# A two-layer gated cross-attention and mixture-of-experts kernel: the second layer's expert gates put on the hidden activations, with the experts summed in PSUM, and a step order of its own for the last batch

## The chip, the cores and the metric

The kernel runs on one core of a Trainium2 chip. The metric is the device time of one execution in microseconds (us). Before the change three runs gave 727.52, 727.86 and 729.48 us, so a median of 727.86 us.

## The reference, cut to what matters

There are four batches of 256 tokens with 128 channels. Each goes through two layers, and each layer is an attention part and a feed-forward part, both with a residual and a gate. The change touches the feed-forward part of the second layer only:

```python
x = x + jnp.tanh(g_xattn[1]) * _L1_xattn_ref(_layernorm(x, axis=-1), ctx_512, ctx_512, ...)
x = x + jnp.tanh(g_ffn[1]) * _L1_ffn_ref(_layernorm(x, axis=-1), ...)

def _L1_ffn_ref(x, gate_W, W1, b1, W2, b2, Ws1, bs1, Ws2, bs2, route_scale):
    B, S, D, E, H, K = (4, 256, 128, 8, 64, 2)
    scores = jax.nn.sigmoid(x @ gate_W) * route_scale
    topk_scores, topk_idx = jax.lax.top_k(scores, K)
    topk_w = topk_scores / topk_scores.sum(-1, keepdims=True)
    onehot = jax.nn.one_hot(topk_idx, E, dtype=x.dtype)
    gate_full = jnp.einsum('bsk,bske->bse', topk_w, onehot)
    h = jax.nn.gelu(jnp.einsum('bsd,edh->bseh', x, W1) + b1, approximate=False)
    y = jnp.einsum('bseh,ehd->bsed', h, W2) + b2
    expert_out = jnp.einsum('bse,bsed->bsd', gate_full, y)
    shared = jax.nn.gelu(x @ Ws1 + bs1, approximate=False) @ Ws2 + bs2
    return expert_out + shared
```

All eight experts (64 hidden units each) are computed for every token, and the gate of an expert is zero where it is not among the token's best two. A gate is a number per token and expert, so it may be put on the expert's output or on its hidden activations.

## The kernel before, in words

The program has eight phases. A phase is the attention of one batch in one layer: phases 0 and 1 are layer 0 of batches 0 and 1, phases 2 and 3 layer 1 of the same two, phases 4 and 5 layer 0 of batches 2 and 3, phases 6 and 7 layer 1 of those. A phase of layer 0 has self- and cross-attention, one of layer 1 has cross-attention only. An attention is cut into cycles of one key tile (128 keys) and eight heads: TensorE (PE) makes the scores (line 1272, four 32-row tiles of the array at once), ScalarE (ACT) takes the exponential of three quarters of them and then of the last quarter (line 749), and PE multiplies them with the values (line 1303, four 32-column tiles at once). The scores of a cycle are written over those of the cycle before, so they wait for its three-quarter exponential.

All other work is cut into named side steps. During phase F the side steps finish the batch of phase F-1 (projection, layer norm, feed-forward) and prepare phase F+1 (its keys, queries, values and shifts). `side_slots` spreads the list of a phase evenly over the phase's units; a cycle has two units, the even one with the scores and the odd one with the values, and a step stands behind its unit on every engine. So the place of a step follows from how many steps the list has. All engines run their queues in order. The side steps on PE write to two PSUM banks in turn, `spare0` and `spare1`; each use waits until the reader of the use before the last one has freed the bank (`spare_take`, `spare_free`).

The feed-forward part of layer 1 stands in the lists `RESTART` (phases 3 and 4, where a layer-0 phase is prepared beside it) and `FINISH` (phase 7 and the epilogue, where nothing is left to prepare). The epilogue comes after the last attention, so nothing runs beside it. Its steps before the change are:

- `xT_ffn`: the normalised tokens are transposed (line 1356) and copied to `xT` (line 1132).
- `hidden` 0 and 1: the first expert layer, four experts each (line 1484, full array); VectorE (DVE) adds the bias and copies to SBUF (lines 1213 and 1214). `hidden` 2: the shared expert's first layer (line 1488) and the router (line 1363); DVE copies both (lines 1217 and 1218).
- `gelu`: ACT takes the router's exponential (line 817), loads the table of Gelu, and applies Gelu to all eight experts at once (line 819) and to the shared one (line 820). DVE does the routing in a chain of small instructions that ends in `combine` (lines 1063 to 1026).
- `gateT`: PE turns `combine` (line 1492) so that the gates stand as extra rows beside the shared activations (they carry the second biases).
- `expert1` 0 to 3: two experts each in the second layer. A matmul contracts over 64 hidden units, in half of the array's rows (line 1499), and gives one expert's output for 128 tokens; DVE scales it by the expert's gate and adds it up in SBUF (lines 1074 and 1076), two instructions an expert.
- `shared`: the shared expert with the second biases (line 1503); DVE adds it (line 1237) and adds the gated sum to the residual (line 1240). The result goes out by DMA (lines 681 and 683).

In `RESTART` the steps `bound`, `count` and `shift` stand between the expert steps. In `shift` PE and DVE load a flag and branch (`exact_max` and `choose_shift`); the branch body is not run here.

## Time and profile before

| | us |
|---|---|
| three runs | 727.52, 727.86, 729.48 |
| the profiled execution's time | 728.57 |
| its span, first to last instruction | 726.6 |
| PE busy | 602.6 (83%) |
| ACT busy | 504.0 (69%) |
| DVE busy | 352.2 (48%) |
| mean granted TensorE clock | 0.936 of full speed |

The span is the time between the first and the last instruction; the 2 us between it and the execution's time lie around them.
### The profile page before, as it was taken

What the parts mean: (1) busy time and instruction counts of PE and PEld (TensorE: products, weight loads), DVE (VectorE), ACT (ScalarE), POOL (GpSimd) and SP (SyncE); (2) the same over time, 40 slices, a digit from 0 to 9 for tenths busy, and PEclk for the clock granted to TensorE, in tenths of its full rate; (3) what the DMA queues carried; (4) which work ended last, traced back from release to release, by engine and by line L of the source; (5) the groups of instructions that cost most, each with busy time, mean ns of one, the idle gap of its engine ahead of it and who ended that gap; (6) DMA issues with size and microseconds to landing.
All of it is one profiled execution on the core that took longest, in us unless ns stands there. A gap on an engine that the chain in (4) does not pass through costs nothing. (4 is left out here: it accounts for less than half of the span.)

```text
span 726.6 us, 16235 instructions
## 1 busy us (share of the span) xinstructions
PE 602.6 (83%) x6711; PEld 333.8 (46%) x6711; DVE 352.2 (48%) x1071; ACT 504.0 (69%) x610; POOL 11.6 (2%) x32
## 2 busy tenths in 40 slices
PE   2758896899989998798887978899978999778755
PEld 1434452456535554344443445456634565334334
DVE  6542360565515754447534574267532675213355
ACT  2429885766798558798576884876678756898821
POOL 3000000000000000000000000000000000000000
PEclk9979997999999999899889997999999999999975
DMA  5365131003020030120401012000300011100000
GB/s 179 82 216 150 52 112 60 2 1 131 8 63 1 2 137 33 24 81 2 143 15 53 30 48 95 9 1 2 136 33 2 1 75 63 34 2 1 2 7 7
DMA packets 30173, 38.11 MB, mean 52 GB/s; under 512 B 10408, under 2 KB 26374, under 8 KB 30086
## 3 DMA queue, kind: packets, MB, share of 16 engines
q1 hardware_dynamic: 29510, 35.30, 14.7%
q0 software_dynamic: 576, 1.57, 0.6%
q8 instruction: 63, 1.03, 0.6%
q14 instruction: 24, 0.20, 0.1%
HBM read 6.77 MB, written 0.52 MB: 10 GB/s over the span
## 5 line engine op out<-in xcount | busy, mean ns | idle before, releaser
L749 ACT ACTIVATE probs<-score_ps 128x1536 f32<-128x1536 f32 (+1 forms) x448 | 432.4, 1012 | 135.2 <-PE score_ps L1272 112.1
L1303 PE MATMUL acc<-probs,vo 128*9 128x256 f32 (+1 forms) x3328 | 231.1, 394 | 20.4 <-ACT probs L749 10.3
L1272 PE MATMUL score_ps<-qo,ko 32*128 32x256 f32 (+1 forms) x1664 | 109.6, 338 | 41.8 <-ACT probs L749 32.3
L1303 PEld LDWEIGHTS acc<-probs,vo 128*9 128x9 f32 (+1 forms) x3328 | 72.9, 91 | 113.9 <-issue 39.3
L1272 PEld LDWEIGHTS score_ps<-qo,ko 32*128 32x128 f32 (+1 forms) x1664 | 64.8, 189 | 113.2 <-ACT probs L749 76.8
L1473 PE MATMUL spare<-xT,w13T 128*128 128x256 f32 x256 | 71.8, 404 | 5.3 <-DVE y L1074 3.3
L992 DVE STREAM_TRANSPOSE turned<-acc 128x512 f32<-128x512 f32 x24 | 17.2, 716 | 97.6 <-PE acc L1303 93.2
L1473 PEld LDWEIGHTS spare<-xT,w13T 128*128 128x128 f32 x256 | 43.5, 189 | 27.4 <-issue 9.0
L1076 DVE SCALAR_TENSOR_TENSOR y<-spare,combine,y 128x128 f32<-128x128 f32 x112 | 34.0, 346 | 22.2 <-PE spare L1499 14.6
L1478 PE MATMUL spare<-w2T,hidT 128*128 128x128 f32 x256 | 36.4, 285 | 2.0 <-DVE hidT L1204 1.8
L814 ACT ACTIVATE q_sign<-spare 128x512 f32<-128x512 f32 x32 | 19.0, 595 | 26.2 <-PE spare L1473 26.2
L1478 PEld LDWEIGHTS spare<-w2T,hidT 128*128 128x128 f32 x256 | 31.5, 191 | 10.1 <-issue 4.3
L1198 DVE SCALAR_TENSOR_TENSOR hidT<-q_sign,spare 128x512 f32<-128x512 f32 x32 | 22.0, 686 | 26.3 <-ACT q_sign L814 25.1
L1443 PE MATMUL spare<-w_cv,cxT 128*128 128x128 f32 (+1 forms) x208 | 33.2, 302 | 0.4 <-ACT vo L799 0.4
L1204 DVE SCALAR_TENSOR_TENSOR hidT<-hidT,spare 128x512 f32<-128x512 f32 x32 | 22.0, 687 | 23.1 <-PE spare L1473 22.2
L1443 PEld LDWEIGHTS spare<-w_cv,cxT 128*128 128x128 f32 (+1 forms) x208 | 27.1, 202 | 11.3 <-issue 9.6
L789 ACT ACTIVATE kf<-spare,qk_b 128x512 f32<-128x512 f32 (+1 forms) x32 | 18.7, 602 | 9.7 <-PE spare L1439 9.6
L1499 PE MATMUL spare<-wf,hidT 64*128 64x128 f32 x128 | 22.3, 341 | 1.1 <-issue 0.7
L1439 PE MATMUL spare<-cxT,w_ck 128*128 128x512 f32 (+1 forms) x64 | 20.6, 422 | 2.3 <-issue 1.7
L799 ACT ACTIVATE vo<-spare 128x512 f32<-128x512 f32 (+1 forms) x32 | 16.5, 515 | 8.5 <-PE spare L1443 7.5
L1499 PEld LDWEIGHTS spare<-wf,hidT 64*128 64x128 f32 x128 | 19.1, 239 | 4.1 <-issue 3.3
L1146 DVE TENSOR_TENSOR cxT<-spare,cxT 64x512 fp32r<-64x512 f32 (+2 forms) x20 | 9.8, 489 | 20.2 <-ACT cxT L779 19.5
(183 smaller groups left out, 509.2 us busy)
## 6 DMA issues: line engine op xcount, KB each, us to landing
ko<-kp_cross SPq DMA_DIRECT2D x26, 800.5 KB, 5.5
raw<-in_L_ffn_w_weight SPq DMA_DIRECT2D x12, 256.0 KB, 3.0
qo<-qp_cross SPq DMA_DIRECT2D x24, 128.0 KB, 2.1
cx<-in_ctx SPq DMA_DIRECT2D x4, 384.0 KB
qo_self<-qp_self SPq DMA_DIRECT2D x12, 128.0 KB, 2.3
ko_self<-kp_self POOLq DMA_DIRECT2D x12, 128.0 KB, 2.6
qo<-zeros SPq DMA_DIRECT2D x8, 128.0 KB, 2.2
xs<-in_x SPq DMA_DIRECT2D x4, 128.0 KB, 3.1
```

The lines of the kernel that those rows point to most:

```text
L749: act.activation(dst, src, ACT.Exp, scale=SCALE).then_inc(probs_ready, 1)
L814: act.activation(gate_tanh, ps[:], ACT.Tanh, scale=0.5).then_inc(tanh_ready, 1)
L1076: ins = dve.scalar_tensor_tensor(ffn[lane][:, t, :], src, combine[:, t, e:e + 1], ffn[lane][:, t, :], ALU.mult, ALU.add)
L1198: spare_free(dve.scalar_tensor_tensor(hidT[:, i % 2, :, :].rearrange("p c t -> p (c t)"), gate_tanh, 1.0, ps[:], ALU.add, ALU.mult), use)
L1204: spare_free(dve.scalar_tensor_tensor(hid, hid, 0.5, ps[:], ALU.mult, ALU.mult), use)
L1272: mm = pe.matmul(score_ps[0:keys, at:at + nq], k_op[rows, PAIR * g + n, kt * P:kt * P + keys], q_op[rows, PAIR * g + n, q0:T], start=(n == ...
L1303: mm = pe.matmul(acc[32 * i:32 * i + D + 1, T * n + q0:T * n + T], v_op[0:keys, kt, h, :], probs[0:keys, k % PROBS, at:at + nq], start=(kt ...
L1439: mm = pe.matmul(ps[:, 0:c1 - c0], ck_w[layer_of(F + 1)][:, n, :], cxT[lane][:, c0:c1], start=(n == 0), stop=(n == 1))
L1443: mm = pe.matmul(ps[0:rows, n * C:n * C + C], cxT[lane][:, kt * P:kt * P + rows].bitcast(F32), cv_w[layer_of(F + 1)][:], start=True, stop= ...
L1473: mm = pe.matmul(ps[:, n * T:n * T + T], w13T[:, 4 * i + 2 * (kind == "up") + n, :], xT[:], start=True, stop=True, skip_group_check=True)
L1478: mm = pe.matmul(ps[:, t * C:t * C + C], hidT[:, i % 2, n, t * P:t * P + P], w2T[:, 2 * i + n, :], start=(n == 0), stop=(n == 1), skip_gro ...
L1499: mm = pe.matmul(ps[:, n * T + t * C:n * T + t * C + C], gelu[rows, c, t * P:t * P + P], wf2[rows, c, :], start=True, stop=True, skip_grou ...
```

## The change

The gates are put on the hidden activations instead of the outputs. A new step `gated` 0 and 1 spreads them: a matmul of one column of `combine`, repeated 64 times as the stationary operand, with the identity gives an expert's gate for 128 tokens on 64 partitions (two experts fill the 128 partitions). DVE multiplies the Gelu'd activations in place by that PSUM tile. Then `expert1` has two steps, one for each 128 tokens: four matmuls contract over two experts each (128 rows), a fifth is the shared expert with the second biases, and all five add up in PSUM. One DVE instruction for each half scales the sum by the layer's gate and adds the residual. The step `shared` is gone.

So the list `EXPERTS1` has four steps instead of five, and in `RESTART` and `FINISH` every step behind the first few moves by up to a unit. The epilogue gets its own list `AT_END`: `hidden` 2 comes first, then the router's work, `hidden` 0 and 1; there ACT reads `hidden` from PSUM and applies Gelu with the bias itself, in place of DVE's copies.

```diff
-EXPERTS1 = [("expert1", k) for k in range(E // 2)] + [("shared", 0)]
+EXPERTS1 = [("gated", 0), ("gated", 1), ("expert1", 0), ("expert1", 1)]
...
+AT_END = ([("yT", 0), ("project", 0)] + LN_FFN + [("xT_ffn", 0), ("hidden", 2), ("gelu", 0), ("hidden", 0), ("hidden", 1),
+          ("gateT", 0)] + EXPERTS1)
...
-        return FINISH
+        return FINISH if F < EPILOGUE else AT_END
...
+                elif kind == "hidden" and F == EPILOGUE and i < 2:
+
+                    ps = spare_wait(act, use)
+                    act.activation(gelu[:, 2 * i, :], ps[:, 0:T], ACT.Gelu, bias=ffn_b[:, 2 * i:2 * i + 1])
+                    ins = act.activation(gelu[:, 2 * i + 1, :], ps[:, T:2 * T], ACT.Gelu,
+                                         bias=ffn_b[:, 2 * i + 1:2 * i + 2])
+                    spare_free(ins, use)
+                    if i == 1:
+                        spare_read(act, use)
+                        act.sem_inc(gelu_ready, 1)
+                elif kind == "gelu" and F == EPILOGUE:
+                    act.wait_ge(z_ready, F)
+                    act.activation(ez[:], logits[:], ACT.Exp, scale=-1.0).then_inc(ez_ready, 1)
+                    shared = (F, "hidden", 2)
+                    ps = spare_wait(act, shared)
+                    spare_free(act.activation(sharedT[0:HID, :], ps[0:HID, 0:T], ACT.Gelu, bias=ffn_b[0:HID, 4:5]), shared)
...
+                elif kind == "hidden" and F == EPILOGUE:
+                    if i == 2:
+                        ps = spare_wait(dve, use)
+                        link(dve.tensor_copy(logits[:], ps[:, T:T + TT * E].rearrange("p (t e) -> p t e", t=TT)))
+                        dve.sem_inc(z_ready, 1)
...
+                elif kind == "gated":
+                    ps = spare_wait(dve, use)
+                    dve.wait_ge(gelu_ready, batch_of(F - 1) + 1)
+                    own = gelu[:, 2 * i:2 * i + 2, :]
+                    spare_free(dve.tensor_tensor(own, own, ps[:].rearrange("p (c t) -> p c t", t=T), ALU.mult), use)
                 elif kind == "expert1":
                     ps = spare_wait(dve, use)
-                    e = 4 * (i // 2) + i % 2
-                    add_expert(lane, e, ps[:, 0:T], i == 0, None)
-                    add_expert(lane, e + 2, ps[:, T:2 * T], False, use)
...
+                    spare_free(dve.scalar_tensor_tensor(ffn[lane][:, i, :], ps[:, 0:C], gates[:, 3:4], res[:, i, :],
+                                                        ALU.mult, ALU.add), use)
...
-                elif kind == "gateT":
+                elif kind in ("gateT", "gated"):
                     pe.wait_ge(combine_ready, F)
                 elif kind == "expert1":
                     pe.wait_ge(gelu_ready, batch_of(F - 1) + 1)
-                elif kind == "shared":
-                    spare_read(pe, (F, "gateT", 0))
+                    for done in (("gateT", 0), ("gated", 0), ("gated", 1)):
+                        spare_read(pe, (F,) + done)
...
+                elif kind == "gated":
+                    for n in range(2):
+                        for t in range(TT):
+                            at = n * T + t * P
+                            for half in range(2):
+                                e = 2 * (2 * i + n) + half
+                                mm = pe.matmul(ps[HID * half:HID * half + HID, at:at + P],
+                                               combine[:, t, e:e + 1].to_broadcast([P, HID]), ident[:],
+                                               start=True, stop=True, skip_group_check=True)
                 elif kind == "expert1":
...
+                    tokens = slice(i * P, i * P + P)
+                    for c in range(E // 2):
+                        pe.matmul(ps[:, 0:C], gelu[:, c, tokens], wf2[:, c, :], start=(c == 0), stop=False,
+                                  skip_group_check=True)
+                    mm = pe.matmul(ps[:, 0:C], sharedT[:, tokens], ws2[:], start=False, stop=True,
+                                   skip_group_check=True)
```

The order of PE's instructions in the epilogue, first before the change, from the transpose of the tokens to the end (`wf` is the weight of either expert layer, `ws` that of the shared expert, `hidT` holds the activations, `xn` the shared ones with the gate rows):

```order
L1356 MATMUL spare<-ident,xn 128x128 x2
L1484 MATMUL spare<-xT,wf 128x256 x4
L1488 MATMUL spare<-xT,ws 64x256
L1363 MATMUL spare<-router_w,xT 128x8 x2
L1492 MATMUL spare<-ident,combine 9x128 x2
L1499 MATMUL spare<-wf,hidT 128x128 x16
L1503 MATMUL spare<-ws,xn 128x128 x2
```

And after the change, in the same place (line 1356 is now 1380, 1484 is 1508, 1488 is 1512, 1363 is 1387, 1492 is 1516):

```order
L1380 MATMUL spare<-ident,xn 128x128 x2
L1512 MATMUL spare<-xT,ws 64x256
L1387 MATMUL spare<-router_w,xT 128x8 x2
L1508 MATMUL spare<-xT,wf 128x256 x4
L1516 MATMUL spare<-ident,combine 9x128 x2
L1523 MATMUL spare<-ident,combine 64x128 x16
L1529 MATMUL spare<-wf,hidT 128x128 x4
L1531 MATMUL spare<-ws,xn 128x128
L1529 MATMUL spare<-wf,hidT 128x128 x4
L1531 MATMUL spare<-ws,xn 128x128
```

The shared expert and the router moved ahead of the first expert layer; 16 matmuls that spread the gates are new; of the second layer's 18 matmuls ten are left.

PE at the start of phase 4, before the change (`L1434` transposes the next batch's context, `L1272` with `L1281` are the scores of self-attention, `L1303` the values):

```order
L1434 MATMUL spare<-ident,cx 128x128 x4
L1272 MATMUL score_ps<-qo_self,ko_self 128x128 x8
L1281 MATMUL score_ps<-later_bf,ident_bf 128x256 x4
L1303 MATMUL acc<-probs,vo_self 9x256 x8
L1434 MATMUL spare<-ident,cx 128x128 x2
L1434 MATMUL spare<-ident,cx 64x65
L1272 MATMUL score_ps<-qo_self,ko_self 128x256 x8
L1281 MATMUL score_ps<-later_bf,ident_bf 128x2x128 x4
L1303 MATMUL acc<-probs,vo_self 9x128 x8
```

And after the change (1434 is now 1458, 1272 is 1296, 1281 is 1305, 1303 is 1327):

```order
L1458 MATMUL spare<-ident,cx 128x128 x4
L1296 MATMUL score_ps<-qo_self,ko_self 128x128 x8
L1305 MATMUL score_ps<-later_bf,ident_bf 128x256 x4
L1327 MATMUL acc<-probs,vo_self 9x256 x8
L1296 MATMUL score_ps<-qo_self,ko_self 128x256 x8
L1305 MATMUL score_ps<-later_bf,ident_bf 128x2x128 x4
L1458 MATMUL spare<-ident,cx 128x128 x2
L1458 MATMUL spare<-ident,cx 64x65
L1327 MATMUL acc<-probs,vo_self 9x128 x8
```

The second part of the context's transposes stands one unit later, behind the next cycle's scores.

PE at the second expert layer of phase 4, after the change (`L1487` is the count of `bound`):

```order
L1296 MATMUL score_ps<-qo,ko 128x256 x8
L1523 MATMUL spare<-ident,combine 64x128 x8
L1327 MATMUL acc<-probs,vo 9x256 x8
L1296 MATMUL score_ps<-qo,ko 128x256 x8
L1487 MATMUL spare<-ones,safe 1x1 x2
L1327 MATMUL acc<-probs,vo 9x256 x8
L1523 MATMUL spare<-ident,combine 64x128 x8
L1296 MATMUL score_ps<-qo,ko 128x256 x8
L1529 MATMUL spare<-wf,hidT 128x128 x4
L1531 MATMUL spare<-ws,xn 128x128
L1327 MATMUL acc<-probs,vo 9x256 x8
```

Between the second `gated` step and the first `expert1` step only the scores of one cycle stand; before the change the `expert1` steps waited for DVE only to free their PSUM bank.

## Rows read from the trace of the kernel before

**Rows 1.** The page: span, and busy time of each engine

```profile
span 726.6 us, 16235 instructions
PE 602.6 (83%) x6711; PEld 333.8 (46%) x6711; DVE 352.2 (48%) x1071; ACT 504.0 (69%) x610; POOL 11.6 (2%) x32
```

**Rows 2.** Chain of waits, phase 7 without side work: start us, us, what

```profile
640.51 0.56 PE score_ps L1272 x7
641.07 1.45 ACT probs L749
```

**Rows 3.** Timeline, an expert cycle of phase 7: start us, us, engine, line, instruction, count

```profile
685.15 0.51 PE L1272 MATMUL score_ps<-qo,ko 32*128 32x256 f32 x8
685.59 1.16 PE L1499 MATMUL spare<-wf,hidT 64*128 64x128 f32 x8
686.67 1.05 PE L1303 MATMUL acc<-probs,vo 128*9 128x256 f32 x16
687.65 0.51 PE L1272 MATMUL score_ps<-qo,ko 32*128 32x256 f32 x8
```

**Rows 4.** Timeline of the epilogue; in brackets idle time before, and what ended it

```profile
705.25 3.75 PE L1484 MATMUL spare<-xT,wf 128*128 128x256 f32 x8 [0.63 <-issue]
...
708.93 0.70 PE L1488 MATMUL spare<-xT,ws 128*64 128x256 f32 x2
...
709.56 0.61 PE L1363 MATMUL spare<-router_w,xT 128*128 128x8 f32 x4
710.21 0.48 DVE L1217 TENSOR_SCALAR raw<-spare,late_b 64x256 f32<-64x256 f32 x1 [0.30 <-PE spare L1363]
...
710.99 0.21 ACT L817 ACTIVATE ez<-logits 128x16 f32<-128x16 f32 x1 [15.90 <-DVEq L1223]
711.22 1.28 ACT L819 ACT_TABLE_LOAD   x1
...
713.48 0.40 ACT L820 ACTIVATE xn<-raw 64x256 f32<-64x256 f32 x1
...
714.18 0.18 DVE L1026 TENSOR_TENSOR combine<-e_rank,red_r 128x16 f32<-128x16 f32 x1
714.41 0.59 PE L1492 MATMUL spare<-ident,combine 128*9 128x128 f32 x2 [4.24 <-DVE combine L1026]
...
714.94 3.09 PE L1499 MATMUL spare<-wf,hidT 64*128 64x128 f32 x16
...
718.45 3.39 PE L1499 MATMUL spare<-wf,hidT 64*128 64x128 f32 x16 [0.42 <-DVE y L1076]
...
723.81 0.49 DVE L1240 SCALAR_TENSOR_TENSOR y<-y,gates,xs 128x256 f32<-128x256 f32 x1
```

**Rows 5.** Stretches of the epilogue: PE, PEld, DVE, ACT, POOL busy (instructions), then PEclk

```profile
704.00:709.00 5.00, 4.37 (x11) 2.81 (x12) 1.30 (x3) 0.00 (x0) 0.00 (x0) 0.50 0.00 0
709.00:712.00 3.00, 1.18 (x6) 0.70 (x6) 2.06 (x7) 0.99 (x2) 0.00 (x0) 0.99 0.00 0
716.00:720.00 4.00, 3.58 (x21) 3.32 (x22) 2.44 (x8) 0.00 (x0) 0.00 (x0) 0.50 0.00 0
```

**Rows 6.** Page, group of line 1204; and timeline, one ACT instruction with a bias

```profile
L1204 DVE SCALAR_TENSOR_TENSOR hidT<-hidT,spare 128x512 f32<-128x512 f32 x32 | 22.0, 687 | 23.1 <-PE spare L1473 22.2
...
557.22 0.72 ACT L789 ACTIVATE kf<-spare,qk_b 128x512 f32<-128x512 f32 x1
```

**Rows 7.** Timeline, start of phase 4

```profile
378.04 0.50 PE L1434 MATMUL spare<-ident,cx 128*128 128x128 f32 x3
378.47 0.51 PE L1272 MATMUL score_ps<-qo_self,ko_self 32*128 32x256 f32 x8
...
383.95 0.44 PE L1356 MATMUL spare<-ident,xn 128*128 128x128 f32 x2 [2.00 <-DVE xn L876]
```

**Rows 8.** Timeline, phase 4 behind the branch of the step shift

```profile
447.23 0.80 PE L1272 MATMUL score_ps<-qo,ko 32*128 32x256 f32 x8 [3.23 <-issue]
...
447.96 2.07 PE L1499 MATMUL spare<-wf,hidT 64*128 64x128 f32 x8
```

More of the change, by code:

```diff
@@ L223 @@
 SPARE_KINDS = ("biases", "turn", "ctxT", "keys", "values", "project", "bound", "count", "xT_attn", "qk_self", "v_self",
-               "q_cross", "xT_ffn", "router0", "gate", "up", "expert", "hidden", "gateT", "expert1", "shared")
+               "q_cross", "xT_ffn", "router0", "gate", "up", "expert", "hidden", "gateT", "gated", "expert1")
 SPARE_PLACE = {}
@@ L1418, in side @@
                     pe.wait_ge(gelu_ready, batch_of(F - 1) + 1)
-                elif kind == "shared":
-                    spare_read(pe, (F, "gateT", 0))
+                    for done in (("gateT", 0), ("gated", 0), ("gated", 1)):
+                        spare_read(pe, (F,) + done)
                 ps = spare_take(pe, use)
@@ L1492, in side @@
                         mm = pe.transpose(ps[0:E + 1, t * P:t * P + P], combine[:, t, :], ident[:])
[L1493 to L1504 removed]
+                elif kind == "gated":
+                    for n in range(2):
+                        for t in range(TT):
+                            at = n * T + t * P
[4 more added lines that the diff above has]
+                                               start=True, stop=True, skip_group_check=True)
+                elif kind == "expert1":
+                    tokens = slice(i * P, i * P + P)
[4 more added lines that the diff above has]
+                                   skip_group_check=True)
                 spare_done(mm, use)
```

19 lines of the change are left out of this document (3 added, 16 removed).

## The prediction, made before the change was timed

> **What bounds the kernel now.** I read the page first. PE is busy for 83% of the span and ACT for 69% [rows 1], but no engine bounds the whole program, so I read the chain of waits next, and then the timeline of the stretches that the change touches. Three kinds of stretch matter.
>
> A bare attention cycle, without side work, lasts 2.05 us: 0.56 from the scores to the exponential, 1.45 for the exponential of three quarters, and 0.04 until the next scores [rows 2]. ACT sets this pace. With an expert step in it the cycle lasts 2.50 us, and PE sets the pace: 0.44 for the scores, 1.08 for the step and 0.98 for the values, each read from start to start [rows 3]. So 2.05 - 0.44 - 0.98 = 0.63 us of side work fits into a cycle free of charge, and what is above it counts in full.
>
> The epilogue is one chain with nothing beside it. From PE's first matmul behind `xT` (705.25) to the end of the last DVE instruction (723.81 + 0.49 = 724.30) it takes 19.05 us [rows 4]. Every edit counts there, and the granted clock counts too: 0.50 from 704 to 709, then 0.99 until 712, and 0.50 from 716 on [rows 5].
>
> The third kind is a wait at a fixed place: PE waits 2.00 us for the normalised tokens at the start of phase 4 [rows 7], and 3.23 us at the branch of `shift`, behind which eight expert records take 2.07 us instead of 1.16 [rows 3, 8].
>
> **The change part by part: the epilogue.** Up to 705.25 nothing changes. I reckon it forward twice, once with PE at the high level from 709 on and once always at the low one.
>
> The shared expert and the router come first. Before, they took from 708.93 to 710.17, 1.24 us [rows 4], across the rise of the clock; at the low level that is 1.24 to 2.48, and I take 1.9, the middle: 707.15. From there to the router's exponential it was 0.82, of which the removed copy of line 1217 was about 0.40 (0.48 less what the next copy overlaps): now 0.42, so 707.57. The exponential and the table load run from 710.99 to 712.50, 1.51 us, so the Gelu table is there at 709.08; before, it was there at 712.50. The shared Gelu takes 0.40 [rows 4], with the bias some 0.47: 709.55.
>
> The routing runs from 710.99 to 714.36, 3.37 us [rows 4]; from 707.57 it ends at 710.94, beside the Gelu's work, and stops being the path. `hidden` 0 runs beside the table load: eight records of line 1484 take 3.75 us, so four take 1.88 and end at 709.03 [rows 4]. Its two Gelus start behind the shared one. No row has a Gelu of 256 columns from PSUM; one ACT instruction of 512 columns with a bias takes 0.72 [rows 6], so one of 256 lies between 0.36 and 0.72. I take 0.95 for two, a little under twice the middle. By the Trainium skill ("ScalarE: Activation LUTs", What ACT_TABLE_LOAD costs) two would be an estimated 0.89 us, from its price per element and per bias operand.
>
> `hidden` 1 needs the bank that the shared Gelu frees at 709.55: 0.94 at the high level, 1.88 at the low one, then its two Gelus: 711.5 or 712.4. This, not the routing, is what is late next, because `gated` 0 needs the bank that these Gelus free.
>
> A `gated` step has eight matmuls, 16 records of 128 columns. Eight records of that size take 1.08 at the high level [rows 3] and 2.0 at the low one [rows 8]. I take 16 as eight, because two experts go to two halves of the array's columns: line 1303 works on four quarters, and its 16 records of 256 columns take 0.98, 61 ns each, where line 1499 takes 135 ns for half the columns [rows 3]. The other end is twice that. Two steps are then 2.2 or 4.0. Then comes DVE's second product, 0.69 as line 1204 has it for this size [rows 6], with 0.1 for the semaphores. The first product and the copy of `gateT` lie beside PE's second step.
>
> `expert1` has ten records on all rows for each half: 10 x 135 ns = 1.35 or 2.5 us, twice. The last DVE instruction is half of line 1240's size, 0.25 to 0.49; I take 0.35 and 0.1. The first of the two is hidden by PE's second half.
>
> Sum at the high level: 711.6 + 2.2 + 0.8 + 2.7 + 0.45 = 717.75, a gain of 6.6 us. At the low level: 712.5 + 4.0 + 0.8 + 5.0 + 0.45 = 722.75, a gain of 1.6. I take 5.0, nearer the high one: before, the level rose behind the run of line 1484 and fell behind the idle stretch from 710.2 to 714.4 [rows 4, 5], and the new order leaves PE no pause of over about 1 us.
>
> **The attention phases.** Phase 7 had four expert steps at 2.50 - 2.05 = 0.45 each, 1.8, and `shared`, which fits into the 0.63. Now it has two `gated` steps at 0.45 and two `expert1` steps at 1.35 - 0.63 = 0.72: 2.34, so 0.55 more. DVE's product (0.8) hides behind a score and a value run, 1.42.
>
> In phases 3 and 4 three steps stand ahead of the branch and one behind it. Ahead: before 3 x 0.45, in phase 4 more, since two of the steps share a cycle (0.45 + 2 x 1.08 - 0.63 = 2.0); now 2 x 0.45 + 0.72 = 1.6. Behind it, at the low level, eight records and the four of `shared` took some 3.0; ten take 2.5. In phase 4 only the scores (0.44) stand between `gated` 1 and `expert1` 0, so PE waits 0.9 - 0.44 = 0.45 there for DVE, with the values, and so all later cycles, queued behind it. I take -0.7 for both phases.
>
> The list is one step shorter, so steps move by up to a unit. At the start of phase 4 the second context transposes move behind the next scores, 378.04 to about 379.0, and ACT's copies move behind a long exponential: 1.0 to 1.45 later. DVE's chain to the layer norm hangs on them, and PE already waits 2.00 for it [rows 7]. I take 1.25. For all other moved steps (the three Gelu table loads above all, which now stand behind the other exponential of a cycle) I bound a phase between -0.5 and +1.5 and take +0.4, three times: 1.2. `shift` and its DMAs on SP's queue come one unit later, about 1 us, with some ten cycles at the level of rows 2 still to run before their reader.
>
> DVE loses 16 scalings and two sums a batch and gains four instructions. In the phases that is hidden either way, since DVE is busy for 48% [rows 1].
>
> Phases: 0.55 - 0.7 + 1.25 + 1.2 = +2.3. With the epilogue's -5.0: -2.7. The profiled execution, 728.57, would be 725.9; it stood 0.71 above the median of the runs, 727.86, so the median would be 725.2.
>
> **The rivals.** *A: the two halves of the columns don't run at once.* No row shows two 64-column tiles together; line 1303 speaks against this rival [rows 3]. Then a `gated` step takes 1.08 more, all above the 0.63: six steps in the phases, 6.5, and 2.2 in the epilogue. 725.2 + 8.7 = 733.9. It turns the sign from about 0.35 us more a step.
>
> *B: PE stays at the low level in the epilogue.* For it: the records of line 1499 from 715 to 722 kept PE at work and the clock stayed at 0.50 [rows 4, 5]; the epilogue now begins with short router matmuls. Against it: the rise behind line 1484, on all rows, as `gated` and `expert1` now are. The gain is 1.6, so -1.6 + 2.3 = +0.7: 728.6. The Trainium skill ("TensorE: Matmul & The Clock Gate", Why this matters for your kernels) says that pauses between bursts of matmuls lead back to the low level; by that rule the pauses for Gelu and for the product could make this rival come true, and the 0.50 behind the idle stretch agrees with it [rows 5].
>
> *C: the moved steps cost their upper bound.* Phases 3, 4 and 7 then lose 1.1 more each: 725.2 + 3.3 = 728.5. For it: phase 4 shows such a wait already [rows 7]. Against it: steps that move apart gain as often as they lose.
>
> **How the numbers follow.** This kernel's measurement tells about 0.3% (2.2 us) from no change, so faster ends at 725.7 and slower begins at 730.0. The forecast has 0.52: 725.2, with its own range 722.3 to 727.8, of which 0.34 faster, 0.16 the same, 0.02 slower. B has 0.18 (0.04, 0.10, 0.04), C 0.18 (0.05, 0.08, 0.05), A 0.12, all slower. Together: 0.43, 0.34, 0.23. The range reaches from the upper gain in the epilogue (6.6) with the phases at +0.6, 721.9, to the low level with C in part, 730.8; A is mostly left out.
>
> **What would show each step.** In the profile of the changed kernel: the Gelu table of the epilogue loaded right behind `hidden` 2, some 3.4 us earlier; `combine` ready before `hidden` 1 is read; a `gated` step of 1.1 us in phase 7 from start to start (2.2 would be A); cycles of 2.5 and 2.8 us there; the wait for `xn` in phase 4 at over 3 us; a granted clock near 1.0 behind 712 in the epilogue (0.5 would be B); and the last output under 14 us behind the epilogue's first feed-forward matmul, instead of 19.05. The prediction is wrong if the phases lose over 4 us, or if the epilogue gains under 2.

## The result, and the profile after

The changed kernel takes 718.6 us (median of 717.01 to 719.18) beside 728.0 for the kernel before, a ratio of 0.9862 with an interval of 0.9845 to 0.9879: 10.0 us less by the ratio and 9.4 by the medians, where 2.7 less were forecast. The time lies below the predicted range. The profiled execution takes 718.61, with a span of 716.6. Of the 10.0 us between the two spans, 5.4 were gained ahead of the start of the last attention cycle and 4.6 behind it. Single executions of x6 and x11 below ran in a slower state; the ratios are those of the fast ones, and the median of x11 in the table of x9 to x12 holds the slow one (695.2 without it).

The page's first rows of the changed kernel answer to [rows 1]. The last row is the page's line of q8, one of two DMA queues that bring instructions (packets, MB, share); it becomes important below.

```profile
span 716.6 us, 16304 instructions
PE 594.6 (83%) x6775; PEld 329.4 (46%) x6775; DVE 335.4 (47%) x1010; ACT 505.1 (70%) x613; POOL 11.6 (2%) x32
...
q8 instruction: 64, 1.05, 0.6%
```

The epilogue of the changed kernel, from its timeline (start us, duration us, engine, line; in brackets the idle time before and what ended it), answers to [rows 4]:

```profile
700.15 1.09 PE L1512 MATMUL spare<-xT,ws 128*64 128x256 f32 x2 [0.63 <-issue]
...
702.73 1.28 ACT L832 ACT_TABLE_LOAD   x1
...
704.03 0.47 ACT L832 ACTIVATE xn<-spare,late_b 64x256 f32<-64x256 f32 x1
...
704.40 0.46 ACT L820 ACTIVATE hidT<-spare,late_b 128x256 f32<-128x256 f32 x1
...
704.64 2.05 PE L1508 MATMUL spare<-xT,wf 128*128 128x256 f32 x4 [0.54 <-ACT xn L832]
...
704.76 0.46 ACT L821 ACTIVATE hidT<-spare,late_b 128x256 f32<-128x256 f32 x1
...
705.91 0.18 DVE L1044 TENSOR_TENSOR combine<-e_rank,red_r 128x16 f32<-128x16 f32 x1
...
707.71 2.72 PE L1523 MATMUL spare<-ident,combine 128*64 128x128 f32 x32 [0.59 <-ACT hidT L821]
...
711.41 1.13 PE L1529 MATMUL spare<-wf,hidT 128*128 128x128 f32 x8 [0.98 <-DVE hidT L1257]
...
712.60 1.06 PE L1529 MATMUL spare<-wf,hidT 128*128 128x128 f32 x8
...
713.91 0.35 DVE L1260 SCALAR_TENSOR_TENSOR y<-spare,gates,xs 128x128 f32<-128x128 f32 x1 [0.77 <-PE spare L1531]
```

From the first feed-forward matmul to the end of the last DVE instruction it is 714.26 - 700.15 = 14.11 us, a little over the prediction's sign of under 14; it was 19.05. The table stands ready 3.86 us behind that matmul instead of 7.25, and the gates are ready (706.09) before the Gelus of `hidden` 1 end (707.57).

The granted clock in the changed kernel's epilogue, as windows (us, then PE, PEld, DVE, ACT, POOL busy, PEclk), answers to [rows 5]:

```profile
704.00:708.00 4.00, 2.87 (x11) 1.73 (x12) 2.26 (x10) 2.05 (x6) 0.00 (x0) 0.50 0.00 0
708.00:712.00 4.00, 3.02 (x37) 2.81 (x35) 1.38 (x2) 0.00 (x0) 0.00 (x0) 0.84 0.02 4
712.00:716.00 4.00, 1.88 (x17) 1.68 (x16) 0.70 (x2) 0.00 (x0) 0.00 (x0) 1.00 0.11 33
```

Two cycles of phase 7 in the changed kernel, against [rows 3]; a `gated` step and an `expert1` step, each behind the values and ahead of the next scores. From score to score they take 2.45 and 2.73 us, where 2.5 and 2.8 were forecast, and the 16 `gated` records hold PE for 681.84 - 680.81 = 1.03:

```profile
679.39 0.51 PE L1296 MATMUL score_ps<-qo,ko 32*128 32x256 f32 x8
679.83 1.05 PE L1327 MATMUL acc<-probs,vo 128*9 128x256 f32 x16
680.81 1.09 PE L1523 MATMUL spare<-ident,combine 128*64 128x128 f32 x16
681.84 0.51 PE L1296 MATMUL score_ps<-qo,ko 32*128 32x256 f32 x8
682.27 1.05 PE L1327 MATMUL acc<-probs,vo 128*9 128x256 f32 x16
683.25 1.16 PE L1529 MATMUL spare<-wf,hidT 128*128 128x128 f32 x8
684.25 0.39 PE L1531 MATMUL spare<-ws,xn 73*128 73x128 f32 x2
684.57 0.51 PE L1296 MATMUL score_ps<-qo,ko 32*128 32x256 f32 x8
```

The wait for `xn` at the start of phase 4, 2.00 in [rows 7], and the code behind the branch of phase 4, low clock and all in [rows 8], now read:

```profile
383.86 0.69 PE L1380 MATMUL spare<-ident,xn 128*128 128x128 f32 x2 [3.62 <-DVE xn L894]
...
445.67 0.51 PE L1296 MATMUL score_ps<-qo,ko 32*128 32x256 f32 x8
447.71 1.05 PE L1327 MATMUL acc<-probs,vo 128*9 128x256 f32 x16 [1.53 <-ACT probs L751]
448.69 1.16 PE L1529 MATMUL spare<-wf,hidT 128*128 128x128 f32 x8
```

The wait grew as forecast. But behind the branch the records run at full pace, and that was not forecast. Counting cycles from 0 in order of their scores, the branch of phase 4 lies in cycle 136 and that of phase 5 in cycle 168. The cycles at the branch of phase 4 gave back 3.6 us against the kernel before, the cycles behind the branch of phase 5 another 2.3; with 1.2 around the start of phase 3, and losses of 1.7 in sum elsewhere, that is the 5.4. (Of the 1.2, 0.7 and 0.9 show in x3 and x8 below as well, which leave the steps of phase 3 as they were, so that part is not shown to be the change's.) In phase 5 the change touches nothing. The row of before that shows what went there is a pause in the middle of a run of value matmuls (timeline of the kernel before):

```profile
541.20 0.61 PE L1303 MATMUL acc<-probs,vo 128*9 128x256 f32 x7 [0.87 <-issue]
544.61 0.84 PE L1303 MATMUL acc<-probs,vo 128*9 128x256 f32 x9 [2.79 <-issue]
```

The changed kernel has no such pause: the same 16 records stand in one piece, behind a branch instruction that takes 1.15 instead of 0.34.

```profile
538.24 1.58 PE L1327 MATMUL acc<-probs,vo 128*9 128x256 f32 x16 [1.62 <-ACT probs L751]
```

### The profile page after: what moved, and what is told of

The parts are those of the page before. It is cut to its first block and busy times, and to the rows that moved or that the text cites. A ratio compares the mean times of both kernels' runs of the same rounds, so it can differ in the third digit from the quotient of the medians.

```text
span 716.6 us, 16304 instructions
## 1 busy us (share of the span) xinstructions
PE 594.6 (83%) x6775; PEld 329.4 (46%) x6775; DVE 335.4 (47%) x1010; ACT 505.1 (70%) x613; POOL 11.6 (2%) x32
## 3 DMA queue, kind: packets, MB, share of 16 engines
q8 instruction: 64, 1.05, 0.6%
## 5 line engine op out<-in xcount | busy, mean ns | idle before, releaser
L1327 PE MATMUL acc<-probs,vo 128*9 128x256 f32 (+1 forms) x3328 | 227.9, 391 | 16.8 <-ACT probs L751 8.8
L1296 PE MATMUL score_ps<-qo,ko 32*128 32x256 f32 (+1 forms) x1664 | 108.1, 335 | 44.0 <-ACT probs L751 40.2
L1094 DVE SCALAR_TENSOR_TENSOR y<-spare,combine,y 128x128 f32<-128x128 f32 x56 | 17.0, 345 | 6.9 <-PE spare L1502 6.6
L1296 PE MATMUL score_ps<-qo_self,ko_self 32*128 32x128 f32 (+1 forms) x128 | 8.5, 329 | 11.7 <-issue 7.3
L1380 PE MATMUL spare<-ident,xn 128*128 128x128 f32 x32 | 7.7, 328 | 12.1 <-DVE xn L894 10.4
```

The costliest lines, as they stand in the source:

```text
L1296: mm = pe.matmul(score_ps[0:keys, at:at + nq], k_op[rows, PAIR * g + n, kt * P:kt * P + keys], q_op[rows, PAIR * g + n, q0:T], start=(n == ...
L1327: mm = pe.matmul(acc[32 * i:32 * i + D + 1, T * n + q0:T * n + T], v_op[0:keys, kt, h, :], probs[0:keys, k % PROBS, at:at + nq], start=(kt ...
```

## The experiments

Two theories stood against each other. Theory 1: the phases' gain comes from where TensorE's code lies. At each `shift` the program branches over the matmuls of the exact maxima, which these inputs never need: by my count of its instructions 138 in the first place, 266 in five and 404 in three. The change shifts this code, by 53 instructions at the branch of phase 3, 86 in phase 4 and 66 in phase 5. Theory 2: the gain comes from the new expert steps and their clock. Ratios are against runs of the kernel before on the same chip; their medians there were 727.4 to 729.9.

**x1 and x2: cut the long block in two.** Two jumps, of 138 and 266 instructions, in the place of one of 404.

```diff
-with pe.If(general == 1):
...
-    for a in calls:
+for a in calls:
+    with pe.If(general == 1):
...
```

> The kernel before, with TensorE's block of exact maxima cut in two where it serves both attentions: one branch over 66 matmuls and one over 130 instead of one branch over 198, three times in the program (at 110.6, 355.2 and 443.6 us of the trace of before). Theory 1 (the time at a branch hangs on how far it jumps: the three long jumps took 2.84, 2.48 and 3.29 us, the other six 0.32 to 0.41): each becomes two short ones of together 0.8, so 2.0, 1.7 and 2.5 us of TensorE's time are saved, and the low clock behind the branch of phase 4 (446.3 to 456.5, some 3 us of slower cycles) may go too; part of the first lies beside slack. Expected 721 to 724 us. Theory 2 (the branch's time is set by where the code lies, or by waits that it merely shows): the time stays within 1 us of 728, some branches stay long.

> The changed kernel with the same cut of the three long blocks. Its long jumps took 2.78, 3.70 and 1.95 us. Theory 1: each becomes 0.8, so up to 2.0, 2.9 and 1.1 us are saved; expected 713 to 715.5 us, and the distance to the kernel before with the same cut shrinks from 9.5 to about 7 if half of what the phases gained beyond the forecast was the branches' time. Theory 2: within 1 us of 718.6.

Measured 0.9999 [0.9981, 1.0017] and 0.9873 [0.9845, 0.9902]: nothing gained. The first of the two branches takes 0.2 to 0.9 us, the second 2.20, 1.82 and 2.97 in x1, 2.18, 2.88 and 1.01 in x2. So my form of theory 1 falls: a jump over 266 instructions stands as long as one over 404. But x1 adds a dozen instructions ahead of phase 5, and there the pause moved: it stands behind 3 of the 16 value records, not 7. A pause that moves with the code is no wait for data.

**x3: only the epilogue changed; x4: the changed kernel with the old spacing.**

```diff
 x3, in phases 3, 4 and 7 with the steps' old code:
-EXPERTS1 = [("gated", 0), ("gated", 1), ("expert1", 0), ("expert1", 1)]
+EXPERTS1 = [("expert1", k) for k in range(E // 2)] + [("shared", 0)]
 x4:
-EXPERTS1 = [("gated", 0), ("gated", 1), ("expert1", 0), ("expert1", 1)]
+EXPERTS1 = [("gated", 0), ("gated", 1), ("expert1", 0), ("idle", 0), ("expert1", 1)]
```

> The expert steps and their places in phases 3, 4 and 7 as in the kernel before; only the last batch's order, its gates on activations and its Gelu with bias from PSUM as in the changed kernel. The epilogue's term of the forecast alone gives 728.0 - 4.9 = 723.1. Theory A (the phases gained because of their own edits: the expert steps and the moved steps of phases 3 and 4): 722.5 to 723.7, and cycle starts up to the end of phase 6 as in the kernel before within 0.5 us. Theory B (the phases' gain of 5.4 us has nothing to do with these edits, but with the code's total size or chance): 718 to 720.

> The changed kernel with one empty place put back between the two expert steps of phases 3, 4 and 7, so that all steps behind it stand one unit later, where the kernel before has them. The forecast's moved-step term (the start of phase 4 +1.25, three others +0.4 each; in the trace of after cycles 115 to 123 lost 1.7 us): if it is real, the time falls by 1.5 to 2.5 us, to 716 to 717, and the wait for xn at the start of phase 4 is back at 2.0. Rival (the moved steps are what let the phases gain, since the branches of phases 3 to 5 come at another moment): the time rises to 721 to 724. No effect: within 1 us of 718.6.

x3: 0.9949 [0.9926, 0.9972], 3.7 us less; its interval, 2.0 to 5.4, holds the forecast's 5.0. In x3 the code lies as in the kernel before up to the epilogue, and phase 5 shows the pause again, behind 7 records. Its cycles were expected to start within 0.5 us of the kernel before's up to the end of phase 6; in its trace they start 3.8 earlier there, so that was missed: two executions of the same code up to there can differ by that much. x4: 0.9840 [0.9815, 0.9866]; its wait for `xn` is back at 2.0 and the phases' gain stays, so the moved steps are not what gained. The 1.6 us by which it lies below the changed kernel are not separated from it by the intervals.

**x5 and x6: the kernel before, its code moved by empty waits.**

```diff
+for _ in range(128):                      # x6: 172
+    pe.wait_ge(const_ready, CONSTS)
```

> The kernel before with 64 empty waits (128 conditions that hold already) at the start of TensorE's program, where it idles for 8.9 us anyway: nothing else changes but that all its later code lies 64 instructions further on. In the changed kernel the code of phase 5 lies 66 further on than in the kernel before, that of phase 4's branch 86. Theory 1 (where code lies decides how long TensorE stands at and behind a branch): phase 5 does as in the changed kernel (the stall of 2.8 us inside the value matmuls of the cycle behind the branch goes, the branch takes 1.1 instead of 0.33; cycle 168 goes from 5.5-6.2 to 3.1-3.6), phase 4 as in the run with the old spacing (70 further on), branch still 3.3: 728.5 - 2.4 = 726.1, between 725 and 727. Theory 2 (the phases' gain comes from the new expert steps, by their work or by the clock): 728.5, within 1.

> The same with 86 empty waits: the branch of phase 4 lies where it lies in the changed kernel, that of phase 5 is 86 further on. Theory 1: phase 5 gains 2.4, the branch of phase 4 takes 1.9 instead of 3.3 (1.3 gained), and if the clock behind it stays high because TensorE stood less long, up to 2.3 more: 728.5 - 3.7 = 724.8, or 722.5 with the clock. Theory 2: 728.5, within 1; the three low stretches from 446 to 456 remain.

0.9947 [0.9928, 0.9966] and 0.9904 [0.9868, 0.9940]: 3.9 and 7.0 us less, from instructions that do nothing. In phases 4 and 5 theory 1 holds place by place: in x5 the pause of phase 5 is gone (cycle 168 takes 3.14 instead of 5.55), the branch of phase 4 is at 3.61 with the low clock behind it; in x6 that branch takes 1.54, and the clock stays up. Other places got worse: x5 has a new pause in phase 2, behind 4 value records, and that cycle is 3.7 us longer than in the kernel before. The nine branches together take 18.9 us in x5 and 15.0 in x6 instead of 10.8; most of what was added, 4.79 and 2.86 instead of 0.33 at the second branch, costs nothing, for the next cycle is shorter by 6.1. The new pause, from x5's timeline:

```profile
282.69 0.61 PE L1305 MATMUL acc<-probs,vo 128*9 128x256 f32 x4 [0.80 <-issue]
285.49 1.88 PE L1305 MATMUL acc<-probs,vo 128*9 128x256 f32 x12 [2.19 <-issue]
```

The windows from 446.5 to 456 of the kernel before and of x6, in this order, with the same half-array expert steps in both:

```profile
446.50:456.00 9.50, 8.77 (x68) 5.13 (x68) 2.66 (x8) 3.88 (x4) 0.00 (x0) 0.50 0.08 22
```

```profile
446.50:456.00 9.50, 7.33 (x108) 3.48 (x104) 0.70 (x2) 8.44 (x9) 0.00 (x0) 1.00 0.06 18
```

**x7 and x13: the changed kernel, its code moved back.** With 190 more instructions phase 5's branch lies 256 behind its place in the kernel before. x7 has them at the program's start, x13 where they are never run.

```diff
 with pe.If(general == 1):
+    for _ in range(380 if F == 3 else 0):   # x13; x7: at the start of the program
+        pe.wait_ge(const_ready, CONSTS)
```

> The changed kernel with 190 empty waits at the start of TensorE's program: with the 66 instructions that it has more there, phase 5's branch then lies 256 instructions behind its place in the kernel before. If places repeat every 256 instructions (a guess from the Trainium skill, page Runtime: NRT and Kernel Launch, section Instruction fetch mechanics, which speaks of blocks of that many), theory 1 says that the stall inside the cycle behind phase 5's branch is back (+2.4) and the branch of phase 4 is at 3.3 again (+1.3 to +3.6): 722.3 to 724.6. Theory 2: 718.6, within 1.

> The changed kernel with 190 empty waits inside the block behind phase 3's branch, which is never run: nothing ahead of that branch changes, its jump grows from 404 to 594 instructions, and all code behind it lies 190 further on, so that phase 5's branch lies 256 instructions behind its place in the kernel before and phase 4's 276. Theory 1 (place): the stall behind 7 value matmuls in phase 5's cycle 168 is back (3.6 to about 5: +1.2 to +2.3), phase 4's branch takes 3.3 instead of 1.9 and one low stretch follows (cycles 132 to 140 +2.4 as in the run with 190 waits at the start); the longer jump of phase 3 costs 0 to 2: 718.6 + 3.6 to 6.7 = 722.2 to 725.3. Theory 2 (the expert steps): 718.6 to 720.6.

x7 took 1.0128 [1.0104, 1.0152], far above both forecasts: the waits are not free at the start (its first scores are 14.5 us late), and a branch of phase 1 stands 3.99 instead of 0.41. x13 is the clean one: 0.9956 [0.9936, 0.9976], 724.3 us, inside what theory 1 expected. Two thirds of the gain are gone. The branch of phase 4 takes 3.29, and the pause of phase 5 is back in both, behind 7 records, as in the kernel before. x13's timeline:

```profile
538.53 0.61 PE L1327 MATMUL acc<-probs,vo 128*9 128x256 f32 x7 [0.87 <-issue]
541.11 1.14 PE L1327 MATMUL acc<-probs,vo 128*9 128x256 f32 x9 [1.97 <-issue]
```

The trace shows what it waits for. In x13 no packet of queue q8 comes from 530.5 to 538.2, and one comes in the pause (DMA queues, window 538.2 to 541.1; packets, MB). That q8 brings TensorE's instructions is seen in x9 below, which differs from the kernel before in TensorE's code alone and has 53 of these packets instead of 63:

```profile
q8 instruction: 1, 0.02, 2.1%
```

The kernel before has none of q8 from 533.3 to 541.9 and one in its pause (window 541.9 to 544.6):

```profile
DMA packets 1, 0.02 MB, mean 6 GB/s; under 512 B 0, under 2 KB 0, under 8 KB 0
...
q8 instruction: 1, 0.02, 2.3%
```

In the changed kernel that packet comes ahead of the branch of 536.78 (window 533 to 536.8):

```profile
q8 instruction: 1, 0.02, 1.6%
```

The same link stands at the branches themselves. In the kernel before and in the changed one the branch of phase 4 ends at 446.91 and 447.40, and the packet ahead of that end at 445.53 and 446.02, 1.38 us earlier each time. All 43 branches of over 0.9 us, in the twelve kernels that keep the jumped-over block, end 1.30 to 1.42 us behind the end of such a packet; the pauses of phase 5 (the kernel before, x1, x3, x7, x8 and x13) end 1.2 to 1.5 behind one. What differs is when the packet starts: 0.98 us behind the start of the long branch of the kernel before, 0.50 ahead of it in the changed kernel.

**x8: the kernel before, its expert steps on all rows.**

```diff
-gelu[rows, c, t * P:t * P + P], wf2[rows, c, :]
+gelu[:, c, t * P:t * P + P], wf2[:, c, :]
```

> The kernel before with its second-layer expert matmuls on all 128 rows instead of 64, so that each sums two experts where the reference has one (the output is not the reference's); number, columns, order and place of all instructions stay. In the trace of before these steps stand in the low clock behind the branch of phase 4 (2.07 us for 8 of them instead of 1.15). Theory 2, the clock's part (steps that use half the array keep the granted clock low; in the changed kernel, whose steps use all rows, the low stretch behind this branch is one or none instead of three): 1.5 to 2.5 us less in cycles 137 to 139, and something in phases 3 and 7: 725 to 727. Theory 1: 728.5, within 1, three low stretches as before.

0.9957 [0.9938, 0.9976], 3.1 us less, at unchanged places: so theory 2 has a share too. The branch of phase 4 takes 3.31, as before (3.29), but behind it the low clock ends sooner (x8's windows):

```profile
445.00:450.00 5.00, 4.67 (x36) 2.88 (x36) 1.37 (x5) 1.94 (x2) 0.00 (x0) 0.66 0.06 16
450.00:454.50 4.50, 3.43 (x57) 1.59 (x56) 0.91 (x2) 3.81 (x4) 0.00 (x0) 1.00 0.12 33
```

Cycles 136 to 139 take 13.5 instead of 15.3. With x6: half-array steps without the long pause ahead of them run at 1.00, so here they don't bring the clock down by themselves; behind the pause the low stretch ended sooner with full-array ones. Of the 3.1, these four cycles show 1.8 in the trace.

**x9 to x12: without the block that is jumped over.** Only the branch stays. x9 is the kernel before, x10 the changed kernel, x11 the one with only the epilogue changed, x12 the one with the old spacing.

```diff
 with pe.If(general == 1):
-    ...
+    pe.sem_inc(slab_scored, sum(SLABS[a] for a in calls))
+    pe.sem_inc(max_turned, len(calls))
```

> The kernel before without the matmuls of the exact maxima on TensorE (a part that the given inputs never reach: only the jump over it is run). The branch stays, but jumps over 3 instructions instead of 266 or 404. Theory 1 (TensorE waits for code that lies far ahead, and the low clock behind phase 4's branch is a result of that wait): the long branches of phases 1, 3 and 4 fall from 2.84, 2.48 and 3.29 to under 0.5, the stall of 2.8 behind phase 5's branch goes, the low stretches behind them shorten: 728.5 - 2.5 - 2.1 - (2.9 + 3.0) - (2.8 + 0.8) = 714, between 712 and 718. Theory 2 (the branches only show waits that would stand elsewhere): 727 to 729.

> The changed kernel without the same block. With no far jump the places of the code can no longer differ much, so the distance to the kernel before without the block is the change's own: theory 1, with the forecast's terms as the traces have them (epilogue -4.9, start and middle of phase 4 +1.5, phase 7 +0.7): 2.7 us below that run. Theory 2 (the expert steps themselves are faster by some 5 us in phases 3 to 5): 9 to 10 us below it.

> The kernel with only the epilogue changed, without the block: the epilogue's term alone, 4.9 us below the kernel before without the block; under theory 1 thus 2 us below the changed kernel without it, under theory 2 some 5 us above it.

> The changed kernel with the old spacing of the steps behind the experts, without the block. The forecast had +2.45 for the moved steps (1.25 at the start of phase 4, three of 0.4 elsewhere); if that is right, this runs 1.5 to 2.5 us below the changed kernel without the block; if moved steps cost nothing, the two agree within 0.7.

| | median, us | ratio to the kernel before |
|---|---|---|
| x9 before | 701.8 | 0.9617 [0.9584, 0.9649] |
| x10 changed | 701.0 | 0.9607 [0.9576, 0.9639] |
| x11 only the epilogue | 696.0 | 0.9548 [0.9513, 0.9583] |
| x12 old spacing | 695.1 | 0.9542 [0.9510, 0.9573] |

All nine branches take 0.20 to 0.33. Code that is never run costs the kernel before about 28 us, twice what I expected: the short jumps cost too, with the low clock behind them (cycles 168 to 171 of phase 5 alone gained 4.2 in x9's trace). The branches' own time fell by 8.9 only, from 10.8 to 1.9; the rest came behind them. And the change as it stands is worth next to nothing here: x10 is level with x9. By the spread of their own runs, differences between these four are known to about 2 us. The epilogue alone gives 5.0 (0.9617 - 0.9548, of 728), as forecast; the phases take 4.3 of it back; the old spacing regains 4.7, so it is the moved steps that cost, and not the new expert steps (x12 and x11 agree, also cycle by cycle: at most 0.7 apart, and 0.1 at the last cycle's start). In the trace of x10 against that of x12, the loss by the last cycle is 6.8: 0.85 in phase 3, 0.4 at the start of phase 4 and 1.3 further on in it, 2.5 in phase 7 (1.4 of it in a low stretch that x12 does not have), and 1.6 in one cycle of phase 5, in another such stretch. Not all of it is the moved steps': the low stretch of phase 7, in cycles 212 and 213, is also in the traces of the kernel before, x15 and x16, which have the old spacing; and the stretch in phase 5 is in no other trace. So the 4.7 of the runs is the size to go by.

**x14: old spacing, and 20 empty instructions for a better place.**

```diff
-EXPERTS1 = [("gated", 0), ("gated", 1), ("expert1", 0), ("expert1", 1)]
+EXPERTS1 = [("gated", 0), ("gated", 1), ("expert1", 0), ("idle", 0), ("expert1", 1)]
...
+for _ in range(40):
+    pe.wait_ge(const_ready, CONSTS)
```

> The changed kernel with the old spacing (717.4) and 20 empty waits at the start, where TensorE is idle: phase 4's branch lies 4 instructions behind its place in the changed kernel, phase 5's where it is in the kernel before with 86 waits. Theory 1: branch of phase 4 1.5 to 2.0 instead of 3.37 and no low stretch behind it (-1.4 and -1.2), cycle 168 2.4 instead of 3.5 (-1.1), the branches of phases 0 to 3 unknown (-2 to +3): 713.7, between 711.5 and 717. Theory 2: 717.4, within 1.

0.9761 [0.9741, 0.9781], 710.3 us: below the expected range, and below both kernels. The branch of phase 4 takes 1.43 and the clock behind it stays up, cycle 168 takes 2.38. Its second branch takes 6.94 us instead of 0.32, and that costs nothing, as the next cycle is shorter by as much. It is the changed kernel with two edits, one line of order and one loop of waits.

**x15 and x16: what the epilogue's gain and the price of a gated step hang on.** x15 is x12 with the last batch in its old order and the bias on VectorE; x16 is x12 with the column halves of the gated matmuls one after the other.

```diff
-        return FINISH if F < EPILOGUE else AT_END
+        return FINISH
...
-                elif kind == "hidden" and F == EPILOGUE and i < 2:
+                elif kind == "hidden" and F > EPILOGUE:
...
```

```diff
-for n in range(2):
-    for t in range(TT):
-        for half in range(2):
+for half in range(2):
+    for n in range(2):
+        for t in range(TT):
```

> The run with the old spacing and without the block (695.1), with the last batch in its old order: places of waiting, router behind the hidden layers, bias added on VectorE; the gates stay on the activations. If the epilogue's gain comes from its order and the Gelu from PSUM, as forecast (its table load 3.4 us earlier), 3.4 to 5.5 us are lost: 698.5 to 700.5. Rival (the gates on activations shorten the end, since the last step sums in PSUM): under 1.5 lost.

> The same base (695.1), with the gated steps' matmuls written one column half after the other instead of in turns, same number and sizes. If the two halves of a pair run beside each other (16 records in 1.09 us), each of the 8 gated steps now takes about 2.1: +1.0 each, 6 of them in the phases and 2 in the epilogue at twice the price when the clock is low there: 703 to 706. If order within the step plays no part: 695.1, within 1.

x15: 0.9619 [0.9599, 0.9639], 5.4 us above x12 by the medians. From the start of the last cycle to the end it takes as long as x9, to 0.1 us: the order with the Gelu from PSUM is the whole gain of the epilogue, the gates on the activations none of it. x16: 0.9601 [0.9577, 0.9625], 4.8 above x12 by the medians and 4.3 by the ratios, where 8 to 11 was expected: order does matter, but at half the price that I gave it. Not all of the 4.8 is the edit's: the two traces are 6.9 apart, and 3.5 of that stands in phases 0 and 1, which have no gated step; from phase 2 on it is 3.4. The group of the gated matmuls (PE by line and form; total us, mean ns), x16 and then x12:

```profile
L1490 PE MATMUL spare<-ident,combine 128*64 128x128 f32 x128 | 13.2, 299 | 0.6 <-ACT hidT L821 0.6
```

```profile
L1490 PE MATMUL spare<-ident,combine 128*64 128x128 f32 x128 | 9.2, 292 | 0.6 <-ACT hidT L821 0.6
```

16 records take 1.58 one half after the other and 1.09 in turns; I had expected 2.1. Whether the unpaired ones still overlap in part or are shorter for another reason no run tells.

## Why the prediction was wrong

**The epilogue's term was right, in part by luck.** Forecast 5.0, trace 4.94, x11 against x9 5.0, x15 against x12 5.4. The order of its steps holds: table 3.4 us earlier, routing off the path, `hidden` 1 late next. But the 5.0 was a choice between 6.6 (the high level from 709 of the old trace on) and 1.6 (always the low one), and the level rose later than it had for this choice: not behind the run of `hidden` 0, but at the `gated` records, some 9 us in (0.50 until 708, 0.84 from 708 to 712). The two Gelus from PSUM took 0.82 from the start of the first to the end of the second (forecast 0.95). By the Trainium skill ("ScalarE: Activation LUTs", What ACT_TABLE_LOAD costs) they were an estimated 0.89, and the trace agrees within a tenth. `gated` began 7.56 us in, later than either reckoning (6.4 and 7.3): the granted clock stood at 0.50 until 708, and the second run of `hidden` took 2.05 instead of 1.88. The ten records of `expert1` gave a little of that back, 1.19 instead of 1.35 a half. Rival B came in part, for the low level of those 9 us, but not to the end: the granted clock was 1.00 from 712 on, and the pause of 0.98 ahead of 711.41 did not bring it down. The rule of the Trainium skill ("TensorE: Matmul & The Clock Gate", Why this matters for your kernels) on pauses between bursts of matmuls, which the prediction put beside this rival, did not decide here.

**The pairing was right.** 16 records in 1.03 us refute rival A. Its price, 1.08 a step, was too high: x16 shows 0.49.

**The expert steps' terms were right in sum, and not one by one.** +0.55 - 0.7 = -0.15 was forecast, x12 against x11 gives -0.4 by ratio (0.9542 - 0.9548, within their intervals) and +0.1 in the traces. By phases the traces have +0.1 in phases 3 and 4, where -0.7 was forecast (part of that for a low clock which these two do not have), and -0.2 in phase 7 up to the last cycle, where +0.55 was forecast: two misses that cancel.

**The moved steps had the right sign and too small a size.** 2.45 was forecast; x10 against x12 gives 4.7 by ratio, known to about 2. The wait for `xn` grew as reckoned (2.00 to 3.62), but other waits gave most of it back: 0.4 was lost there, where I had 1.25. The three terms of 0.4 for other moves were too small: in the traces 0.85 in phase 3, 1.3 in phase 4, 2.5 in phase 7 (1.1 without the low stretch that other traces at the old spacing have too). So rival C was nearer the truth for the change's own work than my forecast. The prediction's own sign of being wrong, phases that lose over 4 us, is just met by the 4.3 of x10 and x11. In all, the change is worth 0.7 us by itself (x9 and x10), which with some 2 us of spread is not told from nothing.

**The step that failed is the one that held all else in the phases fixed.** I read the 3.23 us at the branch [rows 8] as a wait at a fixed place, and its low clock as given. It is neither. It is TensorE waiting for its next block of instructions: 3.29 us in the kernel before, 1.95 in the changed one, 0.21 where the block is left out. So it hangs on where the code lies, and an edit that adds instructions ahead of it can change it. The sum had this at nothing, without a reason; it is the largest term, 6.8 of the 10.0. The account of the 10.0 us (0.9862), in ratios of 728:

| | us | from |
|---|---|---|
| the change's own work, without far jumps | -0.7 | x10 less x9 |
| changed kernel at the old places, beyond that | -2.5 | x13 (-3.2) less the row above |
| places of the code in phases 4 and 5 | -6.8 | changed kernel less x13 |

Each row is known to some 2 us, by the intervals of the runs and their spread. The middle row I put down to full-array steps behind the pause: x8, which changes only that, gains 3.1 [1.8 to 4.5]. That the two agree is shown; that nothing else is in the 2.5 is not. x13 also lengthens one jump in phase 3 (its branch takes 5.13 instead of 3.71), so 6.8 is some 1.4 high and the row above as much low. In the traces the two cycles behind the branches of phases 4 and 5 are 2.0 and 1.4 longer in x13 than in the changed kernel.

What stays open: which places are good. The pause of phase 5 I explain so, though no run shows it by itself: a branch that lies late in a block lands late in the next, whose successor has not been asked for. But the branch of phase 3 took 2.47 in the kernel before and 3.71 in the changed one, where by the same reasoning the later place should have been the better; its packet started 0.03 us behind the start of the branch before, and 1.01 behind it after. And how far an empty instruction helps was found by trial, not reckoned.

## What to carry to other kernels

An "issue" pause in the middle of a run of equal matmuls, or at a branch, is no fixed cost: look whether an instruction packet lands in it, and if so expect that an edit ahead of it, even an empty one, can move the time by several us either way. Before a small change is judged by its time, move the code of both versions by some dozen empty instructions, or take the far jump out of both, and compare there; here that turned a gain of 10 us into one of 0.7, which its spread does not tell from nothing. Where rarely run code stands inline in a long program, the jump over it is worth measuring first: here it cost 28 us of 728, over five times the epilogue's gain.

## What the runs showed of the hardware

TensorE's instructions come in packets of one size: the page of the kernel before has 63 with 1.03 MB, that of the changed kernel 64 with 1.05 MB, 16.4 KB each, and x9 without the block has 53 with 0.87 MB. (The other queue of instructions, q14, has 24 packets in the kernel before and 25 in x9.)

```profile
q8 instruction: 53, 0.87, 0.5%
```

The places repeat every 256 instructions: with the code 256 further on, x13 and x7 have the pause behind the same 7 records as the kernel before. The Trainium skill ("Runtime: NRT & Kernel Launch", Instruction fetch mechanics) describes this: blocks of 16 KiB or 256 instructions, fetched in sequence ahead of use, and a stall where a taken branch leads out of the blocks at hand. The packets' size and the 256 agree. The traces add the price: up to 5.1 us at a jump in phases 1 to 6, 6.9 in phase 0 of x14, and more where the clock falls behind it. They also show that a jump which takes only 0.34 can be paid for seven matmul records later (2.79 us in the kernel before).

An empty wait (two conditions that hold already) took TensorE 0.108 us, from the start of one to the start of the next in x5, x6 and x7. TensorE's first matmul stands at 8.89 us in the kernel before, so part of them was free: 20 did not delay the first scores, 64, 86 and 190 delayed them by 1.1, 3.4 and 14.5 us. The first two delays were caught up by cycle 4.

One execution's trace stood up to 4.7 us from its kernel's median (x3: 719.7 against 724.4). Some places change from one execution to the next: cycle 35 takes 4.7 us in the kernel before and 3.1 in x3, whose code is the same there, and cycles 13 and 14 take 6.7 us together or 8.1 and more. So a difference of under some 3 us between two traces in one place is taken as shown only where several kernels repeat it.
